# Attention and LoRA layer on one core: gates through tanh, x reloaded inside the loop, residual and gate applied to the running sum, mean squares on ScalarE, another order of the start

### What is the reference?

```python
xn = layernorm(x)                                  # x: (2, 512, 512)
q = rms_norm(xn @ wq_a.T) @ wq_b.T                 # 32 heads, 128 + 64 (rope) wide
kv_c, k_pe = split(xn @ wkv_a.T)                   # 64 latents, 64 rope
k_nope, v = split(rms_norm(kv_c) @ wkv_b.T)        # per head
probs = softmax(causal((q_nope @ k_nope.T + rope(q_pe) @ rope(k_pe).T) / sqrt(192)))
s = concat_heads(probs @ v) @ wo.T
logits = xn @ W_router.T                           # 8 experts, the top 2, weights w
lora = sum_e w[e] * (xn @ lora_A[e].T) @ lora_B[e].T * 2
g = silu(xn @ W_base.T + b_base + lora)
out = x + s * g
```

### Which lines change?

- The sigmoid of each gate tile behind the loop is replaced by tanh(g/2) in steps 22 to 29 of iteration 0. GpSimd then forms gate = g + g * tanh(g/2), which is twice silu(g), one operation in each of 16 query units. The factor one half goes into `kvs`, the scale of the output weights.
- x is no longer reloaded in one DMA into `Wbuf` behind the loop but in eight DMAs, one a tile, into its own tensor in iteration 6.
- GpSimd multiplies `acc` (the sum of all groups but the last) with the gate and adds x in the last iteration. VectorE multiplies each of the last group's products with the gate in PSUM and adds it to `acc`; that tile is then stored.
- The second half of the last product with the latents stands one output product earlier.
- In the start, ScalarE computes the mean squares of the latents (Square with a sum) ahead of its copy of the projection; VectorE did it behind the copy. Scores 0 and 1 stand ahead of base products 1 to 3, and VectorE's and GpSimd's orders follow.
- GpSimd's middle iterations are written out instead of a loop.

```diff
@@ block.sync
-            sp.wait_ge(s_drained, DR["M", NP - 1])
-            sp.dma_start(Wbuf[:, :].rearrange("p (t d) -> p t d", t=NT), x_t).then_inc(s_xr, 16)
+                if n // SPI == RELOAD and n % 2 and n % SPI < 2 * NT:
+                    t = n % SPI // 2
+                    sp.wait_ge(s_drained, DR["ffn", NT - 1])
+                    sp.dma_start(xres[:, t, :], x_t[:, t, :]).then_inc(s_xr, 16)
             for t in range(NT):
-                if t < NT - 1:
-                    sp.wait_ge(s_fx, t + 1)
-                else:
-                    sp.wait_ge(s_last, 1)
+                sp.wait_ge(s_drained, DR["out", NT * (NI - 1) + t])
                 sp.dma_start(out_t[:, t, :], acc[:, t, :]).then_inc(s_out, 16)
@@ block.tensor
             query(0, 1)
-            base(0)
             key_query_transposes(4)
             key_query_transposes(5)
-            base(1)
-            key_query_transposes(6)
-            key_query_transposes(7)
-            base(2)
+            base(0)
...
+            scores(0, 0)
+            key_query_transposes(6)
+            key_query_transposes(7)
+            scores(0, 1)
+            base(1)
             pe.wait_ge(s_qkl, NT)
-            scores(0, 0)
-            scores(0, 1)
             query(0, 2)
             query(0, 3)
+            base(2)
             base(3)
...
-                if j in (1, 3):
-                    times_latents(0, NO - 1, j // 2)
+                if j in (1, 2):
+                    times_latents(0, NO - 1, j - 1)
@@ block.scalar
             def copy_projection(t):
                 act.wait_ge(s_pr, t + 1)
+                src = bank[2 + t % 2]
+                act.activation(qn[:, t, 0:QL], src[:, cQ:cQ + QL], ACT.Square, scale=QL ** -0.5, accum_out=ms[:, t, 0:1])
+                ins = act.activation(cf[:, t, :], src[:, cC:cC + KL], ACT.Square, scale=KL ** -0.5, accum_out=ms[:, t, 1:2])
+                if t % GT == GT - 1:
+                    ins.then_inc(s_ms, 1)
                 act.activation(pr[:, t, :], bank[2 + t % 2][:, 0:C1], ACT.Copy).then_inc(s_prc, 1)
...
+            def gate_tanh(t):
+                act.wait_ge(s_drained, DR["ffn", NT - 1])
+                act.activation(tanh[:, t, :], gate[:, t, :], ACT.Tanh, scale=0.5).then_inc(s_th, 1)
             for s in range(SPI):
                 step(0, 0, s)
+                if 22 <= s < 22 + NT:
+                    gate_tanh(s - 22)
...
-            def sigmoid(t):
-                act.activation(sig[t], gate[:, t, :], ACT.Sigmoid).then_inc(s_sig, 1)
@@ block.gpsimd
+                if GATES <= u < GATES + 2 * NT:
+                    pool.wait_ge(s_qa, u + 1)
+                    complete_gate(u - GATES)
                 low_query(it, u)
+            def complete_gate(i):
+                t = i // 2
+                if i % 2 == 0:
+                    pool.wait_ge(s_th, t + 1)
+                    pool.tensor_tensor(tanh[:, t, :], tanh[:, t, :], gate[:, t, :], ALU.mult).then_inc(s_tg, 1)
+                else:
+                    pool.wait_ge(s_tg, t + 1)
+                    pool.tensor_tensor(gate[:, t, :], gate[:, t, :], tanh[:, t, :], ALU.add).then_inc(s_g, 1)
+            def gate_sum(t):
+                pool.wait_ge(s_drained, DR["out", NT * (NI - 2) + t])
+                pool.tensor_tensor(acc[:, t, :], acc[:, t, :], gate[:, t, :], ALU.mult).then_inc(s_pm, 1)
+            def add_residual(t):
+                pool.wait_ge(s_pm, t + 1)
+                pool.tensor_tensor(acc[:, t, :], acc[:, t, :], xres[:, t, :], ALU.add).then_inc(s_fx, 1)
...
-            for t in range(NT - GV):
-                pool.wait_ge(s_sig, t + 1)
-                pool.tensor_tensor(gate[:, t, :], gate[:, t, :], sig[t], ALU.mult).then_inc(s_g, 1)
-            pool.wait_ge(s_xr, 16)
-            for t in range(NT - 1):
-                pool.wait_ge(s_fm, t + 1)
-                pool.tensor_tensor(acc[:, t, :], acc[:, t, :], xres[t], ALU.add).then_inc(s_fx, 1)
+            pool.wait_ge(s_g, NT)
+            gate_sum(0)
+            pool.wait_ge(s_xr, 16 * NT)
+            for t in range(1, NT):
+                gate_sum(t)
+                add_residual(t - 1)
+            add_residual(NT - 1)
@@ block.vector
-            def squares(t):
...
+                    if i >= NT * (NI - 1):
+                        dve.wait_ge(s_g, NT)
+                        dve.tensor_tensor(src[:, :], src[:, :], gate[:, t, :], ALU.mult).then_inc(s_lg, 1)
+                        dve.wait_ge(s_lg, t + 1)
+                        dve.wait_ge(s_fx, t + 1)
                     dve.tensor_tensor(acc[:, t, :], acc[:, t, :], src[:, :], ALU.add).then_inc(s_drained, 1)
...
-            def apply_gate(t):
-                dve.wait_ge(s_drained, DR["out", NT * (NI - 1) + t])
-                if t < NT - GV:
-                    dve.wait_ge(s_g, t + 1)
-                dve.tensor_tensor(acc[:, t, :], acc[:, t, :], gate[:, t, :], ALU.mult).then_inc(s_fm, 1)
...
-            apply_gate(NT - 1)
-
-            dve.wait_ge(s_fm, NT)
-            dve.wait_ge(s_xr, 16)
-            dve.tensor_tensor(acc[:, NT - 1, :], acc[:, NT - 1, :], xres[NT - 1], ALU.add).then_inc(s_last, 1)
```

More of the change, by code:

```diff
@@ L57 @@
 MASKED = -1e37
-GV = 2
+GATES = 8
+RELOAD = NI - 2
 LEAD = 3
@@ L167, in attention_kernel @@
         acc = sb("acc", [P, NT, D])
-        xTh, xTl = sb("xTh", [P, KD, B * S], f32r), sb("xTl", [P, KD, B * S], f32r)
+        with ExitStack() as early:
+            xTh, xTl = (early.enter_context(nc.sbuf_tensor(n, [P, KD, B * S], f32r)) for n in ("xTh", "xTl"))
+        tanh, xres = sb("tanh", [P, NT, D]), sb("xres", [P, NT, D])
         hwT = sb("hwT", [P, NT, P])
@@ L200, in attention_kernel @@
         s_hw, s_wt = sem("lora_hidden_ready"), sem("expert_weights_ready")
-        s_sig, s_g = sem("sigmoid_ready"), sem("gate_ready")
+        s_th, s_tg, s_g = sem("tanh_ready"), sem("tanh_gated"), sem("gate_ready")
         s_full, s_drained = sem("filler_psum"), sem("filler_drained")
@@ L212, in attention_kernel @@
         s_acc0 = sem("acc_zeroed")
-        s_fin, s_fm, s_fx, s_xr, s_out = (sem("attn_out_final"), sem("gated"), sem("residual_added"),
-                                          sem("x_reloaded"), sem("stored"))
-        s_last = sem("last_tile_done")
+        s_pm, s_fx, s_xr, s_out = (sem("sum_gated"), sem("residual_added"), sem("x_reloaded"), sem("stored"))
+        s_lg = sem("last_product_gated")
         s_base, s_based = sem("base_psum"), sem("base_drained")
@@ L237, in attention_kernel @@
         kc = st("kc", [P, NT, KL + ROPE])
-        eps = st("eps", [P, 1])
+        eps = st("eps", [P, 2])
         early_root = st("early_root", [P, 1])
@@ L262, in attention_kernel @@
         Mh, Ml = sb("Mh", [P, GP, D], f32r), sb("Ml", [P, GP, D], f32r)
-        sig = [t[:, :] for t in q32 + qs]
         block = ctx.enter_context(nc.Block())
@@ L268, in attention_kernel @@
         out_t = out.rearrange("b (q p) d -> p (b q) d", p=P)
-        xres = [Wbuf[:, t * D:(t + 1) * D] for t in range(NT)]
         @block.sync
@@ L615, in rms_roots @@
                 act.wait_ge(s_ms, g + 1)
-                act.activation(ms[:, g * GT:(g + 1) * GT, :], ms[:, g * GT:(g + 1) * GT, :], ACT.Sqrt).then_inc(s_rms, 1)
+                act.activation(ms[:, g * GT:(g + 1) * GT, :], ms[:, g * GT:(g + 1) * GT, :], ACT.Sqrt,
+                               bias=eps[:, 1:2]).then_inc(s_rms, 1)
             def copies(g):
@@ L691, in _ @@
             act.wait_ge(s_eps, 1)
-            act.activation(early_root[:, :], eps[:, :], ACT.Sqrt)
+            act.activation(early_root[:, :], eps[:, 0:1], ACT.Sqrt)
             root(0)
@@ L723, in _ @@
             high_kq(7)
-            high_query(0, 1)
-            act.wait_ge(s_ed, 1)
-            act.activation(eg[:, :], gap[:, :], ACT.Exp).then_inc(s_ex, 1)
             def step(it, k, s):
@@ L749, in _ @@
             exps(0, 1)
+            high_query(0, 1)
+            act.wait_ge(s_ed, 1)
+            act.activation(eg[:, :], gap[:, :], ACT.Exp).then_inc(s_ex, 1)
             high_probs(0, 0)
+            def gate_tanh(t):
+                act.wait_ge(s_drained, DR["ffn", NT - 1])
+                act.activation(tanh[:, t, :], gate[:, t, :], ACT.Tanh, scale=0.5).then_inc(s_th, 1)
             for s in range(SPI):
                 step(0, 0, s)
+                if 22 <= s < 22 + NT:
+                    gate_tanh(s - 22)
             with act.Fori(1, NI - 1) as i:
@@ L755, in _ @@
                     step(i, 1, s)
-            def sigmoid(t):
-                act.activation(sig[t], gate[:, t, :], ACT.Sigmoid).then_inc(s_sig, 1)
             for s in range(SPI):
                 step(NI - 1, NI - 1, s)
-                if s >= SPI - 2:
-                    for t in range(NT)[2 * (s - SPI + 2):(2 if s < SPI - 1 else NT)]:
-                        sigmoid(t)
             high_latent_out(0, NO - 1)
@@ L833, in finish_rope @@
                 pool.wait_ge(s_qa, u + 1)
```

(61 more changed lines are left out.)

### Where does the old version spend its time?

How to read it: one execution, slowest core, us unless ns; L and a number is a source line. 1 busy time by engine, 2 the same in 40 slices (tenths; PEclk the granted TensorE clock), 3 DMA queues, 4 the chain that set the end, 5 groups by cost and what they waited for, 6 DMA issues and landing times. The chain is left out here.

```text
span 541.1 us, 11027 instructions
## 1 busy us (share of the span) xinstructions
PE 476.4 (88%) x3088; PEld 370.4 (68%) x3088; DVE 430.2 (79%) x1350; ACT 384.8 (71%) x1049; POOL 371.1 (69%) x316
## 2 busy tenths in 40 slices
PE   4878879997999898989998999899989999999682
PEld 3767667766777676767776777677767776776461
DVE  6897778468888877888788878887888788788786
ACT  3552278457788877887788788877887788888740
POOL 0645737536687867877777787777887787777077
PEclk9999979998999999999999999999999999999897
DMA  7540047626878787868876887687768765897574
GB/s 284 185 124 21 2 82 151 117 57 133 189 130 144 135 186 144 149 124 187 154 151 124 192 155 150 124 184 156 152 115 185 155 129 107 182 151 124 95 198 155
DMA packets 197681, 76.90 MB, mean 142 GB/s; under 512 B 172816, under 2 KB 189840, under 8 KB 197520
## 3 DMA queue, kind: packets, MB, share of 16 engines
q1 hardware_dynamic: 197216, 75.54, 66.7%
q10 hardware_dynamic: 432, 1.00, 0.5%
HBM read 24.60 MB, written 2.10 MB: 49 GB/s over the span
## 5 line engine op out<-in xcount | busy, mean ns | idle before, releaser
L685 ACT ACTIVATE probsHL<-bank,rinv 128x128 f16<-128x128 f32 (+3 forms) x256 | 134.9, 527 | 61.9 <-DVE rinv L1070 47.4
L1062 DVE SCALAR_TENSOR_TENSOR probsHL<-bank,rinv,probsHL 128x128 f16<-128x128 f32 (+3 forms) x256 | 139.6, 545 | 43.0 <-ACT probsHL L685 39.8
L818 POOL TENSOR_TENSOR ql<-q,qh 128x512 fp32r<-128x512 f32 x64 | 82.4, 1287 | 87.4 <-ACT qh L668 87.3
L1054 DVE CUSTOM_DVE_ANT_0 bank<-bank,mask 128x128 f32<-128x128 f32 (+3 forms) x256 | 125.6, 491 | 20.3 <-PE bank L506 20.1
L674 ACT ACTIVATE bank<-bank,nmax 128x128 f32<-128x128 f32 (+3 forms) x256 | 128.1, 501 | 8.5 <-DVE nmax L1054 7.9
L506 PE MATMUL bank<-kTh,qh 128*128 128x128 f32 (+3 forms) x256 | 98.2, 384 | 28.3 <-DVE probsHL L1062 25.9
L506 PEld LDWEIGHTS bank<-kTh,qh 128*128 128x128 f32 x256 | 48.5, 190 | 68.8 <-DVE probsHL L1062 47.7
L792 POOL TENSOR_TENSOR q<-q,CQ 64x512 f32<-64x512 f32 x60 | 77.0, 1283 | 24.0 <-DMA qs<-q 19.3
L506 PE MATMUL bank<-kTl,qh 128*128 128x128 f32 (+3 forms) x256 | 83.3, 325 | 0.0
L506 PE MATMUL bank<-kTh,ql 128*128 128x128 f32 (+3 forms) x256 | 83.3, 325 | 0.0
L795 POOL TENSOR_TENSOR q<-q,qs 64x512 f32<-64x512 f32 x60 | 76.6, 1277 | 4.7
(11 more groups left out here) (122 smaller groups left out, 876.1 us busy)
## 6 DMA issues: line engine op xcount, KB each, us to landing
Wbuf<-in_wp SPq DMA_DIRECT2D x64, 144.0 KB, 3.1
qs<-q SPq DMA_DIRECT2D x120, 64.0 KB, 2.4
Wbuf<-in_wp SPq DMA_DIRECT2D x64, 112.0 KB, 2.9
xin<-in_x SPq DMA_DIRECT2D x8, 256.0 KB, 4.7
probsT<-probsHL SPq DMA_TRANSPOSE x128, 4.0
Wbuf<-in_x SPq DMA_DIRECT2D x1, 2048.0 KB, 10.0
out<-acc SPq DMA_DIRECT2D x8, 256.0 KB, 2.0
Wbuf<-in_wb SPq DMA_DIRECT2D x1, 1024.0 KB, 9.9
```

The source lines that it names most:

```text
L685: act.activation(PN[n // 2 % 4][:, f:f + w], sBank[n % 4][:, 0:w], ACT.Identity, scale=rinv[:, n // 2 % 4, n % 2:n % 2 + 1]).then_inc(s_ph, 1)
L818: pool.tensor_tensor(ql[u % 4][:, :], q32[u % AHEAD][:, :], qh[u % 4][:, :].bitcast(f32), ALU.subtract)\
L1054: dve.tensor_tensor_reduce(sBank[n % 4][:, 0:w], sBank[n % 4][:, 0:w], mask[:, S - w:S], 1.0, -MASKED, ALU.add, ALU.min, nmax[:, n % 8:n % ...
L1062: dve.scalar_tensor_tensor(out=dst[:, f + w:f + 2 * w], in0=sBank[n % 4][:, 0:w], scalar=rinv[:, n // 2 % 4, n % 2:n % 2 + 1], in1=dst[:, ...
```

### What were the times without the change?

| | |
|---|---|
| time, median of 3 runs | 542.17 us (541.46 to 544.37) |
| the profiled execution's own time; its span | 542.91 us; 541.1 us |
| TensorE busy | 476.4 us, 88% |
| VectorE busy | 430.2 us, 79% |
| ScalarE busy | 384.8 us, 71% |
| GpSimd busy | 371.1 us, 69% |
| chain that ended last, by line | DMA Wbuf<-in_x 2%, POOL acc L884 2% |

### Did it help?

The kernel now needs 1.1% less time.

The changed kernel takes 536.72 us (median of 4 runs, 535.69 to 537.64) against 542.01 us for the kernel before in the same series; the recorded ratio is 0.9885, with a 95% interval of 0.9862 to 0.9908 (the two medians divided give 0.9902, which lies in it). It is 1.1% faster by the ratio. The forecast was 532.0 us with a range up to 536.0. The median lies 0.7 us above that; as a share of the 542.17 us that the forecast started from, the end of the range is 0.9886, so the result stands at the edge of the range.

What follows compares the result with a forecast made beforehand. The prediction took the end to hang on the reload of x and GpSimd's additions, not TensorE. End 8.7 us and start 2 us gained, 0.5 us lost in the loop: -10.2 us, so 532.0 us, 528.5 to 536.0 in 8 of 10 cases.

Steps and rivals of the forecast that it cites:

- The end: Behind the loop: reload, sigmoids and last additions go, GpSimd's 16 operations fill its idle time; 8.7 us gained.
- The start: Ahead of the loop: TensorE's waits for VectorE's drains of base products (2.21 and 1.71 us) shrink; 2 us gained.
- The step that failed: In the loop: tanh, 16 GpSimd operations and eight loads fall mostly into waits; 0.5 us lost.
- The rival on the other side: ScalarE in the loop: each tanh costs two 1.28 us table loads, 20.5 us in all, about 552 us; any slowdown 0.04.
- The fear for ScalarE's squares: Start: ScalarE's two squares, between TensorE's product and the copy of the next x tile, lose about 1 us a tile.

### Why the kernel became 1.1% faster, and why by less than forecast

**The main cause** is the end. From the copy of the last but one latent product (copy 30) to the end of the span the kernel takes 19.8 us instead of 28.6, that is 8.8 us less.

The marks in this part: each kernel has 32 copies of a latent product by ScalarE, numbered 0 to 31, one every 8 of the loop's 256 steps; the "third scores" are TensorE's last score product ahead of the loop. All times between marks are from one profiled execution of each kernel.

What the end hung on was elementwise work behind the last group of heads. With the new end but the old start it took the same 19.8 us. Loading x in the loop while the rest stays behind it left the end at 27.5 us and the time where it was (ratio 0.9993, 0.9970 to 1.0017), although that load, 9.98 us, was the longest piece of the old chain. With gates and x ready early, but the sum multiplied by the gate behind the loop, the end took 24.3 us: each of VectorE's multiplications then has both inputs in SBUF and took 1.3 us on the chain beside GpSimd's additions, against 0.69 with GpSimd idle. Gating the old sum and adding x on GpSimd while it was idle (14.29 us in the kernel before), and gating each of the last products in PSUM at 0.70 us, brings the other 4.4. How they share it was not tried, nor what the second latent product a tile earlier gives alone.

The Trainium skill says in "SBUF — State Buffer", "Who interferes with whom", that a VectorE instruction with two SBUF inputs contends with a GpSimd instruction that reads SBUF. The traces agree: in the kernel before the two engines' operations took 1,328 and 1,650 ns on average with both at it, and in the changed kernel, where one of VectorE's inputs is in PSUM, 699 and 1,275 ns.

**The end was forecast rightly**: 8.7 us by the sum of idle GpSimd time, 1.5 us a tile and 3.1 us for the last store. Its mechanism held: a tile of the last four takes 1.5 to 1.6 us as said, and GpSimd was done in time (at 524.2 us) at 1.28 us an operation, never at 1.7. That the size came out to 0.1 us is in part luck, since two errors cancel: from copy 30 to the end of VectorE's last operation it takes 17.4 us where the forecast comes to 16.8, and the last store takes 2.5 us instead of 3.1. That last piece also varies between kernels, from 2.5 to 3.6 us in those with the new end.

**The start** was put at 2 us. It gives 3.0 to the third scores, and with the new start alone in the old kernel 2.8 to 3.2 us stood at every later mark up to the end of the span (ratio 0.9923, 0.9889 to 0.9958). In the changed kernel only 1.83 us are left at copy 0. The loss of 1.2 us goes with the clock of TensorE: from 64 to 90 us its mean granted clock is 0.80, against 0.87 in the kernel before. In the view by stretches (length, five busy times, granted clock, DMA share, GB/s) the kernel before has:

```profile
64.00:90.00 26.00, 21.54 (x111) 16.66 (x113) 19.52 (x64) 18.41 (x52) 15.66 (x15) 0.87 0.50 101
```

and the changed kernel, in the same view:

```profile
64.00:90.00 26.00, 22.34 (x117) 17.00 (x116) 18.89 (x63) 19.42 (x55) 13.24 (x12) 0.80 0.58 112
```

The stretch from the third scores to copy 0 follows this clock in all eight kernels, whichever start they have:

| mean granted clock, 64 to 90 us | kernels | third scores to copy 0, us |
|---|---|---|
| 0.93 | two with the old start, two with the new | 25.3, 25.3, 25.3, 25.0 |
| 0.87 | the kernel before, two with the new start | 25.8, 25.8, 25.8 |
| 0.80 | the changed kernel | 27.0 |

That the clock differs between kernels with one and the same start is seen; what decides it was not tried. The third scores themselves start at 61.1 to 62.7 us in the five kernels with the new start and at 65.0 to 65.9 in the three with the old one, 3.5 us apart at the mean. So one pair of traces gives the start's worth to about a microsecond, and the 2 us of the forecast were too low for the start itself.

**The step that failed** is the loop: tanh, GpSimd's operations and the loads "fall mostly into waits; I take 0.5 us back". They took 4.4 us between copies 0 and 30, and 5.5 and 6.5 us in two other kernels that have all three.

- The tanh operations cost 2.2 us: the stretch between copies 1 and 2, which holds seven of the eight, took 17.54 to 17.57 us in four kernels with them and 15.38 or 15.39 in four without. All eight are only 5.1 us of ScalarE's time, and without them ScalarE was busy 12.1 of 15.4 us. The time shows up as TensorE's wait: a next block of scores needs VectorE's low half of the probabilities four blocks before, and that comes behind ScalarE's high half. The waits between copies 1 and 2 (who waited for whom; us in total, times, longest), in the kernel before:

```profile
PE bank L506 <- DVE probsHL L1062: 2.4, 4, 1.1
```

and in the changed kernel without GpSimd's gate operations, with tanh:

```profile
PE bank L504 <- DVE probsHL L1051: 4.4, 5, 1.9
```

  That is 2.0 us more, with the granted clock at 1.00 in both. In the changed kernel itself these waits are 3.0 us, but the clock is 0.90 there and TensorE's busy time 14.5 us instead of 12.9; the stretch is as long. An average of free time did not say that an operation put between two steps of this chain is free.
- GpSimd's 16 operations cost about 1 us where they alone were left out (111.0 against 112.0 us from copy 2 to copy 10); over all kernels the two groups lie 1.9 us apart at the mean. In that stretch of the kernel before GpSimd waited 19.5 us for ScalarE over 16 query units, 1.2 us a unit, and an operation takes 1.29; in the changed kernel 3.0 us of that wait are left. The exact cost is open, since kernels without these operations vary by 1.4 us in that stretch, and the one with the shortest time there also lacks tanh.
- The loads of x cost 1.4 us at the mean between copies 23 and 24, in six of six kernels (16.3 to 16.7 us against 15.0 and 15.2), whether the granted clock there was 0.90 (two of the six) or 1.00. The mean share of the DMA engines rises from 0.78 to 0.93 in that stretch, and GpSimd's rope waits 3.4 us for a swap instead of 2.0. The DMA issues of that stretch (count, KB each, us to landing) in the kernel before:

```profile
qs<-q SPq DMA_DIRECT2D x6, 64.0 KB, 2.6
...
probsT<-probsHL SPq DMA_TRANSPOSE x5, 4.1
```

and in the changed kernel:

```profile
xres<-in_x SPq DMA_DIRECT2D x5, 256.0 KB, 3.2
qs<-q SPq DMA_DIRECT2D x6, 64.0 KB, 3.1
...
probsT<-probsHL SPq DMA_TRANSPOSE x5, 4.4
```

Together: 8.8 at the end and 1.8 of the start, less 4.4 in the loop, is 6.2 us of the span, where 10.2 were forecast. The same kernel without the tanh operations and GpSimd's 16 has a ratio of 0.9823 (0.9783 to 0.9863) against 0.9885 (0.9862 to 0.9908); the intervals touch, and the 2.2 us between copies 1 and 2 are the part that stands out of the scatter, in four kernels against four.

**The rival on the other side**, two function table loads for each tanh (about 552 us), did not come about. The changed kernel has only two table loads, one before the first root and one before the first exponential, against three in the kernel before, whose sigmoid needed one of its own (1.28 us). The Trainium skill has exp and tanh in one set ("ScalarE: Activation LUTs", "Table sets: the hidden batching unit"), and the trace agrees: no load stands beside the tanh operations. **The fear for ScalarE's squares** between projection and copy was not borne out: TensorE's last projection product began at 43.02 us instead of 43.98.

### What carries over to other kernels?

Work moved out of the end into a tuned loop is paid there: 5.1 us of ScalarE, 20.6 of GpSimd and 2 MB of loads cost 4.4 us, though each engine had free time on average. Price such a move by the wait of the stretch it lands in and by its place among the steps of the chain, and put it where an engine has one long idle time, as GpSimd had before the end. The last and longest piece of a chain is not what it costs: look at what ends just before it, since that is what is left once the piece is gone.

### What did the runs show of the hardware?

- VectorE's multiplication or addition of 128x512 float32 takes 0.70 us with one input in PSUM, GpSimd at work or not. With both inputs in SBUF it takes 0.69 us while GpSimd is idle and up to 1.75 us while GpSimd works. GpSimd's own goes from 1.28 to 1.65 us on average where both engines are at it without a pause; where its operation started first it kept 1.30 us and VectorE's took 1.41.
- Between 66 and 76 us the mean granted clock was 0.66 to 0.83 in all eight kernels, behind waits of TensorE for VectorE (0.4 to 1.7 us each, between 60 and 72 us). The stretch from the third scores to copy 0 took 25.0 to 25.3 us with a mean clock of 0.93 between 64 and 90 us, 25.8 with 0.87 and 27.0 with 0.80. Kernels with the new start fell into all three of these.
- No function table was loaded between exponentials and tanh; the sigmoid behind exponentials had a load of 1.28 us before it.
